# Rebuilding the stage across tokens: turns that accumulate, keys and weights in PSUM, biases on ScalarE

## The chip, the cores and the metric

One Trainium2 chip, one of its cores. The metric is the device time of one execution in microseconds (us), the median of several runs. Names as in the profile: PE is TensorE, DVE is VectorE, ACT is ScalarE, POOL is GpSimd, SP is SyncE.

## The reference, cut to what matters

A decoder of two layers on x of 8 x 256 tokens of 128 features. Layer 0 is attention, cross attention and an expert network; layer 1 is the stage this document is about, then cross attention with relative positions and an expert network. Each part gets the normed x and is added to x. The stage:

```python
def dynamic_conv_tbc(x, dyn_w, dyn_b):          # x: [T,B,C], K = 15 taps, H = 16 heads of 8
    w = jax.nn.softmax((x @ dyn_w.T + dyn_b).reshape(t, b, H, K), axis=-1)
    xpad = jnp.pad(x, ((PAD_L, K - 1 - PAD_L), (0, 0), (0, 0)))
    ...
    for k in range(K):
        out = out + w[..., k:k + 1] * xh[k:k + t]
qkv = x @ in_proj_w.T + in_proj_b
q, k, v = jnp.split(qkv, 3, axis=-1)
q = q * D ** (-0.5)
...
scores = jnp.einsum('ntd,nsd->nts', qh, kh)
attn = jax.nn.softmax(scores, axis=-1)
o = jnp.einsum('nts,nsd->ntd', attn, vh)
...
conv_out = dynamic_conv_tbc(v, dyn_w, dyn_b)
cat = jnp.concatenate([attn_out, conv_out], axis=-1)
return cat @ out_proj_w.T + out_proj_b
```

The first axis of x, of length 8, is the sequence here (T = 8), and the 256 positions are the batch. So for each of 256 positions and 16 heads there is an 8 by 8 score matrix over inner size 8, and a convolution with 15 taps over a sequence of 8.

## The kernel before

The phases follow one another; each ends with all engines meeting. `across_phase` (L1553 to L1992) is the stage. x lies in SBUF as 16 tiles of 128 positions by 128 features; tile 2t + half holds token t (of 8) of one half of the positions. Every engine runs its instructions in the order in which they are written, and waits on counting semaphores; no planner is involved.

Front. DVE takes statistics of the tiles in four chunks of four tiles (`norm_stats`, L779 and L782), POOL the inverse roots (first chunk, then the other three), DVE writes the normed tiles (L1784), PE turns each chunk (`norm_turn`, L808) and ACT copies it out of PSUM (`norm_copy`, L814), so that xnT has features on partitions. PE then makes, for each tile m of 16, q, k and v at once (`into`, L1912: 384 columns), which DVE copies with the bias to the SBUF tile qkv (`projected`, L1792). Separately v is made once more with features on partitions (`v_into`, L1925, 512 columns, bias by ACT at L1729), since the tap logits need it so (L1942); DVE adds their bias (`tap_logits`, L1798). PE does the first projections of chunk 0 while POOL takes the roots of the other chunks.

Taps. For each half: maximum on DVE (L1804), subtraction on POOL (L1679), exponential on ACT (L1742), sum and reciprocal on DVE (L1809, L1811), product on POOL (L1686).

Main loop. The 16 pairs (half, t), numbered m, form four groups of four. For each m DVE multiplies the query of token t with the keys of all 8 tokens (`scores`, L1825, 1024 elements per partition, both operands in SBUF) and adds up over the 8 features of a head (L1827); four of the sixteen products, the odd m of the second half, are made by POOL (L1716). Per group DVE subtracts the maximum (`less_max`, L1835, L1838), ACT exponentiates (L1754), DVE sums (`weight_sum`, L1845, L1847). DVE multiplies weights with values (`weigh`, L1855) and POOL taps with values (`convolve`, L1699). PE adds both up over the 8 tokens: eight matmuls with the identity as the stationary operand and the product as the moving one, accumulated in PSUM (`add_up`, L1955). DVE divides by the sum (`normalise`, L1864) and ACT copies the convolution (L1748) into cat, PE turns cat (L1967), ACT copies it (L1761), PE multiplies by the output weights (L1975), and DVE adds the result to x (`residual`, L1876). DVE and PE run scores of group g, weighing of group g - 1 and outputs of group g - 2 interleaved.

Of the kernel before, what the change touches and what calls it, by code (L numbers as in the profile page):

```python
# [18 lines left out]
P = 128  # L19
# [1532 lines left out]

def across_phase(nc, name, x_all, ident, w_in, b_in, w_dyn, b_dyn, w_out, b_out):  # L1553
# [7 lines left out]
    with ExitStack() as ctx:  # L1561
# [11 lines left out]
        bin_b = sb("bin_b", [P, 3 * D])  # L1573
# [4 lines left out]
        qkv = [sb(f"qkv{i}", [P, T, 3 * D]) for i in range(2)]  # L1578
        vT = sb("vT", [P, TILES * P])
        bv = sb("bv", [P, 1])  # L1580
# [3 lines left out]
        score = [sb(f"score{i}", [P, T, T, H]) for i in range(2)]  # L1584
        astat = [sb(f"astat{i}", [P, T, 1, H]) for i in range(2)]
        arec = [sb(f"arec{i}", [P, T, H, 1]) for i in range(2)]
        product = [sb(f"product{i}", [P, T, D]) for i in range(2)]
        wproduct = [sb(f"wproduct{i}", [P, T, D]) for i in range(2)]
        pproduct = [sb(f"pproduct{i}", [P, T, D]) for i in range(2)]
        cproduct = [sb(f"cproduct{i}", [P, T, D]) for i in range(2)]  # L1590
        cat = [sb(f"cat{i}", [P, T, 2, D]) for i in range(2)]
        catT = [sb(f"catT{i}", [P, 2, P]) for i in range(2)]

        inP = [ps(f"inP{i}", [P, 3 * D]) for i in range(2)]

        by_t = [t[:, :].rearrange("p (t d) -> p t d", d=D) for t in n.turnP]
        attP = [ps("attP", [P, T // 2, D])[:, :, :], by_t[0]]
        convP = [ps("convP", [P, T // 2, D])[:, :, :], by_t[1]]
        catP = [ps("catP", [P, 2, P])[:, :, :], inP[0][:, 0:2 * P].rearrange("p (c d) -> p c d", d=P)]
        outP = [ps("outP", [P, D])[:, :], inP[1][:, 0:D]]  # L1600
# [3 lines left out]
        s_in_mm = sem("s_in_mm")  # L1604
        s_qkv = sem("s_qkv")
        s_vT_mm = sem("s_vT_mm")
        s_vT = sem("s_vT")
# [9 lines left out]
        s_pprod = sem("s_pprod")  # L1617
        s_score = sem("s_score")
        s_amax = sem("s_amax")
        s_aexp = sem("s_aexp")  # L1620
        s_asum = sem("s_asum")
        s_arec = sem("s_arec")
        s_weigh = sem("s_weigh")
        s_att = sem("s_att")
        s_attn = sem("s_attn")
        s_cprod = sem("s_cprod")
        s_conv = sem("s_conv")
        s_convn = sem("s_convn")
        s_cat_mm = sem("s_cat_mm")
        s_cat = sem("s_cat")  # L1630
# [3 lines left out]
        HT = T // 2  # L1634
        GROUPS = 2 * HALVES

        def pooled(m):

            return (m - T) // 2 if m >= T and m % 2 else None

        def group(g):
            half, j = divmod(g, 2)
            return half, range(HT * j, HT * (j + 1))

        def outD(m):

            return n.turnP[m % 2][:, 0:H * TAPS]
# [426 lines left out]
```

## Time and profile before

| | us |
|---|---|
| time before, median of 3 runs | 933.67 (931.93 to 935.02) |
| the profiled execution's own time | 934.61 |
| span of the profile | 932.9 |
| busy: PE / DVE / ACT / POOL | 731.6 / 607.8 / 389.3 / 439.7 |

The span is what the profile covers of its execution. Rows of the timeline give start, duration, engine, line, operation, tile written <- tiles read, shapes and count, and in brackets the idle time before and who ended it. The duration of an instruction includes its latency; successive instructions of an engine can overlap a little. Of a PE matmul each record is one pass. The granted clock is a share of 2.4 GHz: 0.50 is 1.2 GHz.

### The profile page before, as it was taken

The page shows a single profiled execution, that of the slowest core. Times are in us where ns is not written, and L with a number is a line of the kernel's source. Part 1 is how long each engine was busy: PE and PEld are TensorE (multiplying, and loading weights), DVE is VectorE, ACT ScalarE, POOL GpSimd, SP SyncE. Part 2 cuts the span into 40 slices and gives each one's busy share as a digit, 9 for nine tenths or more (in the row PEclk, how much of TensorE's full clock was granted, in tenths as well). Part 3 has the DMA queues.
Part 4 walks back from the last instruction along what each step waited for, and adds up shares of the span by engine and source line. Part 5 has one row for each costly group of instructions (what it writes and reads, how often), then busy time and mean ns, then how long its engine had stood idle before and what let it go on. Part 6 is the DMA issues. An engine that isn't in the chain of part 4 may idle for free. (4 is left out here: it accounts for less than half of the span.)

```text
span 932.9 us, 16722 instructions
## 1 busy us (share of the span) xinstructions
PE 731.6 (78%) x5744; PEld 537.4 (58%) x5744; DVE 607.8 (65%) x1324; ACT 389.3 (42%) x838; POOL 439.7 (47%) x500
## 2 busy tenths in 40 slices
PE   1689999999997389999608367794789999539972
PEld 1356666666664288888505267793356665229751
DVE  5787888888882572545365999754477876354553
ACT  1147777777766103555302100111147767311430
POOL 4554245554500424777533775613434441161774
PEclk9999999999999577999958687897579999757996
DMA  5323244646410101111230000002736460010113
GB/s 164 108 80 103 80 121 98 131 100 149 104 36 2 46 1 33 53 52 53 73 90 1 0 1 1 1 1 48 169 103 150 106 138 3 4 46 1 53 52 118
DMA packets 73007, 62.29 MB, mean 67 GB/s; under 512 B 9786, under 2 KB 64890, under 8 KB 72762
## 3 DMA queue, kind: packets, MB, share of 16 engines
q1 hardware_dynamic: 68958, 53.09, 23.0%
q0 software_dynamic: 3968, 8.13, 2.8%
q8 instruction: 49, 0.80, 0.4%
q14 instruction: 32, 0.26, 0.1%
HBM read 34.59 MB, written 26.18 MB: 65 GB/s over the span
## 5 line engine op out<-in xcount | busy, mean ns | idle before, releaser
L580 DVE TENSOR_REDUCE self_cross_mx<-self_cross_maxP 128x2 f32<-128x512 f32 x256 | 166.7, 702 | 45.9 <-PE self_cross_maxP L664 45.1
L497 ACT ACTIVATE self_cross_prob<-self_cross_scoresP 128x512 f32<-128x512 f32 x256 | 139.2, 604 | 25.9 <-PE self_cross_scoresP L686 24.9
L664 PE MATMUL self_cross_maxP<-stackK,stackQ 96*128 96x256 bf16 x512 | 103.3, 287 | 3.4 <-DVE self_cross_mx L580 2.3
L580 DVE TENSOR_REDUCE relative_mx<-relative_maxP 128x2 f32<-128x512 f32 x128 | 82.9, 685 | 33.3 <-PE relative_maxP L664 32.5
L686 PE MATMUL self_cross_scoresP<-stackQ,stackK 98*128 98x256 bf16 x512 | 98.0, 275 | 2.7 <-DMA stackQ<-self_cross_mparts 2.6
L497 ACT ACTIVATE relative_prob<-relative_scoresP 128x512 f32<-128x512 f32 x128 | 69.4, 601 | 17.9 <-PE relative_scoresP L686 17.5
L395 POOL TENSOR_TENSOR self_cross_parts<-self_cross_qk,self_cross_parts 128x512 bf16<-128x512 f32 x16 | 18.5, 1156 | 117.6 <-ACT self_cross_parts L475 57.2
L1164 POOL DMA_INDIRECT result_rows<-ffn_y,ffn_put x62 | 61.0, 984 | 21.7 <-issue 16.2
L700 PE MATMUL self_cross_outP<-self_cross_prob,Vp 128*32 128x256 f32 x1024 | 68.5, 385 | 1.4 <-ACT self_cross_prob L497 1.2
L1392 DVE TENSOR_TENSOR ffn_hlo<-ffn_hTP,ffn_hhi 128x512 fp32r<-128x512 f32 (+1 forms) x62 | 36.5, 589 | 46.3 <-ACT ffn_hhi L1226 46.3
L686 PEld LDWEIGHTS self_cross_scoresP<-stackQ,stackK 98*128 98x128 bf16 x512 | 44.6, 99 | 35.0 <-ACT self_cross_prob L497 14.4
L664 PEld LDWEIGHTS self_cross_maxP<-stackK,stackQ 96*128 96x128 bf16 x512 | 45.0, 101 | 28.9 <-DVE self_cross_mx L580 22.3
L664 PE MATMUL relative_maxP<-stackK,stackQ 96*128 96x256 bf16 x256 | 54.4, 301 | 4.2 <-DVE relative_mx L580 2.1
L1522 PE MATMUL ffn_yP<-experts_down,ffn_hhi 128*128 x202 | 54.6, 342 | 0.7 <-DVE ffn_hlo L1392 0.6
L686 PE MATMUL relative_scoresP<-stackQ,stackK 98*128 98x256 bf16 x256 | 49.1, 278 | 4.0 <-DMA stackQ<-relative_mparts 3.9
L1699 POOL TENSOR_TENSOR across_cproduct<-across_qkv,across_taps 128x1024 f32<-128x1024 f32 x16 | 41.0, 2570 | 22.0 <-PE across_turnP L1955 11.4
L1159 POOL DMA_INDIRECT ffn_xn<-token_rows,ffn_take x39 | 37.8, 970 | 20.7 <-issue 11.0
L1209 ACT ACTIVATE ffn_xhi<-ffn_xTP 128x128 fp32r<-128x128 f32 x62 | 17.1, 277 | 66.7 <-PE ffn_xTP L1484 66.2
L1523 PE MATMUL ffn_yP<-experts_down,ffn_hlo 128*128 x202 | 44.6, 221 | 0.0
L700 PEld LDWEIGHTS self_cross_outP<-self_cross_prob,Vp 128*32 128x32 f32 x1024 | 26.8, 109 | 26.2 <-issue 10.5
L1103 POOL MEMSET ffn_power<- 128x16 f32 x2 | 0.2, 114 | 82.7 <-POOLq L57 82.7
L1522 PEld LDWEIGHTS ffn_yP<-experts_down,ffn_hhi 128*128 128x128 f32 x202 | 38.1, 188 | 1.3 <-issue 1.3
(337 smaller groups left out, 1793.0 us busy)
## 6 DMA issues: line engine op xcount, KB each, us to landing
stackQ<-part_scratch SPq DMA_DIRECT2D x48, 192.0 KB, 3.4
part_scratch<-self_cross_parts SPq DMA_DIRECT2D x32, 192.0 KB, 2.4
stackK<-part_scratch SPq DMA_DIRECT2D x32, 192.0 KB, 4.6
part_scratch<-self_cross_parts SPq DMA_DIRECT2D x32, 128.0 KB, 2.1
self_cross_raw<-experts SPq DMA_DIRECT2D x8, 512.0 KB, 3.7
ffn_rows<-result_rows SPq DMA_DIRECT2D x12, 256.0 KB, 3.9
part_scratch<-relative_parts SPq DMA_DIRECT2D x16, 192.0 KB, 2.9
relative_raw<-experts SPq DMA_DIRECT2D x8, 384.0 KB, 3.1
```

What stands on the lines that cost most here:

```text
L395: eng.tensor_tensor(parts[:, 1, :, :], qk32[:, :, :], parts[:, 0, :, :], ALU.subtract).then_inc(s_part, 1)
L497: act.activation(prob[q % 2][:, m % QUAD, :, :].rearrange("p b c -> p (b c)"), scoresP[m % SBANKS][:, :, :].rearrange("p b c -> p (b c)"), ...
L580: dve.tensor_reduce(mx[v % 2][:, :, k:k + 1], maxP[m % 2][:, :, :], AX.X, ALU.max).then_inc(s_max, 1)
L664: ins = pe.matmul(maxP[m % 2][:, c, :], stackQ[v % STACKS][0:ROWS_MAX, k, c * P:(c + 1) * P], stackK[v % STACKS][0:ROWS_MAX, head_of(v, k) ...
L686: ins = pe.matmul(scoresP[m % SBANKS][:, c, :], stackK[v % STACKS][:, head_of(v, k), c * P:(c + 1) * P], stackQ[v % STACKS][:, k, :], star ...
L700: ins = pe.matmul(outP[32 * g:32 * g + 32, k % 2, :], Vp[v % VBUFS][:, c, at:at + 32], prob[k % 2][:, g, c, :], start=(c == 0), stop=(c == ...
L1159: pool.indirect_dma_start(xg[i % GATHERS], None, xtab, bass.IndirectOffsetOnAxis(ap=take[:, i:i + 1], axis=0)).then_inc(s_gather[i % GATHE ...
L1164: pool.indirect_dma_start(ytab, bass.IndirectOffsetOnAxis(ap=put[:, i:i + 1], axis=0), y[i % YBUFS][:, :], None)\
L1392: dve.tensor_tensor(hlo[i % 2][:, :], hTP[i % 2][:, 0:n_down * P], hhi[i % 2][:, :].bitcast(F32), ALU.subtract)\
L1522: pe.matmul(dst[:, 0:2 * P], hhi[i % 2][:, cols], both, start=(k == 0), stop=False, skip_group_check=True)
L1523: ins = pe.matmul(dst[:, 0:P], hlo[i % 2][:, cols], hi, start=False, stop=(gated and k == n_down - 1), skip_group_check=True)
L1699: pool.tensor_tensor(cproduct[m % 2][:, :, :].rearrange("p s (h d) -> p s h d", d=HD), qkv[half][:, :, 2 * D:].rearrange("p s (h d) -> p s ...
```

## The change

The main loop's score products all go to DVE. Keys are no longer copied to SBUF token by token: q, k and v are all made with features on partitions, four chunks of 512 columns each (`project`), and ACT adds the biases while it copies them to SBUF (`projected`, one bias per partition, so three small bias DMAs take the place of two). PE turns q and v back (`turn_back`), ACT copies them to SBUF; k is turned into PSUM (`keys`), one half of the positions at a time, and stays there as an operand of the products. Scores and weights also live in PSUM, two buffers of one group. The weights are divided by their sum before they are used, not the result after. An add-up is eight turns (is_transpose) that accumulate, with the product as the stationary operand and the identity as the moving one, so that the sum comes out turned, and one ACT copy per group takes it to catT; cat and its turns are gone. Output and residual are per group. attP and convP have one buffer each. The order in DVE's and ACT's programs changes with it.

```diff
-        inP = [ps(f"inP{i}", [P, 3 * D]) for i in range(2)]
...
+        keyP = ps("keyP", [P, T, D])
+        weightP = [ps(f"weightP{i}", [P, HT, T, H]) for i in range(2)]
+        attP = ps("attP", [P, HT * P])
+        convP = ps("convP", [P, HT * P])
+        outP = n.turnP
+        projP = [attP[:, :], convP[:, :], weightP[0][:, :, :, :].rearrange("p a b c -> p (a b c)")]
+        backP = weightP[1][:, :, :, :].rearrange("p a b c -> p (a b c)")
...   # POOL
-                        pool.tensor_tensor(pproduct[pooled(m) % 2][:, :, :], q, qkv[half][:, :, D:2 * D], ALU.mult)\
-                            .then_inc(s_pprod, 1)
...   # ACT
+            norm_copy(act, n, 0)
+            act.wait_ge(s_w, 128)
+            norm_copy(act, n, 1)
+            for c in range(CHUNKS):
+                projected(c, 2)
+                if c + 2 < CHUNKS:
+                    norm_copy(act, n, c + 2)
+                projected(c, 0)
+                projected(c, 1)
+                turned_back(c, 0)
+                turned_back(c, 1)
             tap_exp(0)
+            act.wait_ge(s_key, 2)
             tap_exp(1)
+            for g in range(GROUPS + 1):
+                if g < GROUPS:
+                    score_exp(g)
...
+                    convolved(g)
+                if g >= 1:
+                    weighed(g - 1)
...   # DVE
             def scores(m):
+                if m % T == 0:
+                    dve.wait_ge(s_back, 2 * CHUNKS)
+                    dve.wait_ge(s_key, 2 * (half + 1))
...
+                q = qS[:, t, half:half + 1, :].to_broadcast([P, T, D])
+                dve.tensor_tensor(src[:, :, :], keyP[:, :, :], q, ALU.mult).then_inc(s_prod, 1)
+                dve.wait_ge(s_prod, m + 1)
+                dve.tensor_reduce(weightP[g % 2][:, m % HT, :, :], src[:, :, :].rearrange("p s (h d) -> p s h d", d=HD),
...
+            def normalise(g):
+                dve.wait_ge(s_aexp, g + 1)
+                dve.tensor_reduce(rec[:, :, 0, :].rearrange("p t (h o) -> p t h o", o=1), by_source, AX.X, ALU.add).then_inc(s_asum, 1)
...
+                dve.tensor_tensor(weightP[g % 2][:, :, :, :], weightP[g % 2][:, :, :, :],
+                                  rec[:, :, :, :].to_broadcast([P, HT, T, H]), ALU.mult).then_inc(s_anorm, 1)
...   # weigh: weights from PSUM, values from SBUF
+                                  w.to_broadcast([P, T, H, HD]),
+                                  vS[:, :, half, :].rearrange("p s (h d) -> p s h d", d=HD), ALU.mult).then_inc(s_weigh, 1)
...
+            for i in range(TILES):
+                tap_logits(i)
+            tap_max(0)
+            scores(0)
             tap_sum(0)
             tap_max(1)
+            scores(1)
+            for g in range(GROUPS + 1):
                 for t in range(HT):
+                    m = HT * g + t
+                    if g < GROUPS and m >= 2:
+                        scores(m)
+                    if g >= 1 and t == 0:
+                        normalise(g - 1)
+                    if g >= 1:
+                        weigh(HT * (g - 1) + t)
+                    if g == 0 and t == 2:
+                        tap_sum(1)
                     if g >= 2 and t == 2:
                         residual(g - 2)
                 if g < GROUPS:
                     less_max(g)
+            residual(GROUPS - 1)
...   # PE
+            def keys(half):
+                if half == 0:
+                    pe.wait_ge(s_proj[1], CHUNKS)
+                    pe.wait_ge(s_dyn, TILES)
+                else:
+                    pe.wait_ge(s_prod, T)
+                for s in range(T):
+                    at = (HALVES * s + half) * P
+                    ins = pe.transpose(keyP[:, s, :], kT[:, at:at + P], ident[:, :])
...
+            norm_turn(pe, n, 1, lambda i: xn[1][:, i, :], ident)
+            for c in range(CHUNKS):
+                pe.wait_ge(n.s_xnT, c + 1)
+                project(c, 2)
+                project(c, 0)
+                project(c, 1)
+                if c + 2 < CHUNKS:
+                    norm_turn(pe, n, c + 2, lambda i: xn[c % 2][:, i, :], ident)
+                turn_back(c, 0)
+                dyn(CT * c)
+                dyn(CT * c + 1)
+                turn_back(c, 1)
+                dyn(CT * c + 2)
+                dyn(CT * c + 3)
+            keys(0)
...   # add_up
-                    ins = pe.matmul(dst[g % 2][:, m % HT, :], ident[:, :], product[m % 2][:, s, :],
-                                    start=(s == 0), stop=(s == T - 1))
+                    ins = pe.matmul(dst[:, (m % HT) * P:(m % HT + 1) * P], product[m % 2][:, s, :], ident[:, :],
+                                    is_transpose=True, start=(s == 0), stop=(s == T - 1))
...
+            for g in range(GROUPS + 1):
+                if g == 2:
+                    keys(1)
                 for t in range(HT):
+                    if 1 <= g:
+                        add_up(attP, wproduct, s_weigh, HT * (g - 1) + t, s_att, s_attT)
                     if g < GROUPS:
+                        add_up(convP, cproduct, s_cprod, HT * g + t, s_conv, s_convT)
                     if g >= 2 and t == 1:
+                        output(g - 2)
+            output(GROUPS - 1)
```

`turn_back(c, 0)` turns v of chunk c as soon as v is projected; `turn_back(c, 1)` turns q into the same PSUM bank and waits until ACT has copied v out. `dyn(i)` is the tap product of tile i as before. `output(g)` is eight matmuls into one bank.

## Rows read from the trace of the kernel before

**Rows 1.** Stretches: us, PE, PEld, DVE, ACT, POOL busy, granted clock, DMA share, GB/s

```profile
502.00:510.00 8.00, 8.00 (x29) 5.32 (x28) 5.41 (x13) 2.66 (x3) 0.00 (x0) 1.00 0.01 2
524.10:549.60 25.50, 10.15 (x64) 9.65 (x64) 25.23 (x16) 3.03 (x3) 20.73 (x7) 0.70 0.00 1
600.00:630.50 30.50, 28.18 (x222) 27.32 (x223) 20.79 (x26) 4.08 (x10) 4.87 (x3) 0.90 0.00 1
```

**Rows 2.** Timeline, DVE: second group's first product, first residual, the last residual

```profile
545.16 1.16 DVE L1825 TENSOR_TENSOR across_product<-across_qkv 128x1024 f32<-128x1024 f32 x1
...
588.14 0.29 DVE L1876 TENSOR_TENSOR x_all<-across_outP,x_all 128x128 f32<-128x128 f32 x1 [5.44 <-PE across_outP L1975]
...
637.24 0.29 DVE L1876 TENSOR_TENSOR x_all<-across_inP,x_all 128x128 f32<-128x128 f32 x1 [0.38 <-PE across_inP L1975]
```

**Rows 3.** Groups by line and shape, the stage: busy, mean ns, idle before

```profile
L1855 DVE TENSOR_TENSOR across_wproduct<-across_qkv,across_score 128x1024 f32<-128x1024 f32 x16 | 25.0, 1564 | 0.6 <-PE across_turnP L1955 0.6
L1825 DVE TENSOR_TENSOR across_product<-across_qkv 128x1024 f32<-128x1024 f32 x12 | 24.0, 2003 | 0.0
...
L1838 DVE TENSOR_TENSOR across_score<-across_score,across_astat 128x512 f32<-128x512 f32 x4 | 6.8, 1690 | 0.1
...
L1845 DVE TENSOR_REDUCE across_arec<-across_score 128x64 f32<-128x512 f32 x4 | 4.1, 1029 | 0.0
...
L1864 DVE TENSOR_TENSOR across_cat<-across_attP,across_arec 128x512 f32<-128x512 f32 x2 | 1.4, 676 | 0.0
```

**Rows 4.** Timeline, DVE, a stretch in which POOL runs nothing

```profile
604.45 1.21 DVE L1825 TENSOR_TENSOR across_product<-across_qkv 128x1024 f32<-128x1024 f32 x1
605.70 1.22 DVE L1827 TENSOR_REDUCE across_score<-across_product 128x128 f32<-128x1024 f32 x1
606.84 1.22 DVE L1855 TENSOR_TENSOR across_wproduct<-across_qkv,across_score 128x1024 f32<-128x1024 f32 x1
```

**Rows 5.** Timeline: DVE reading PSUM beside a POOL instruction

```profile
512.34 3.47 POOL L1679 TENSOR_TENSOR across_taps<-across_taps,across_tstat 128x1920 f32<-128x1920 f32 x1 [10.82 <-DVE across_tstat L1804]
...
513.73 0.55 DVE L1792 TENSOR_TENSOR across_qkv<-across_inP,across_bin_b 128x384 f32<-128x384 f32 x1
```

**Rows 6.** Timeline of the front: projections, turn, taps

```profile
492.04 1.88 PE L1925 MATMUL across_attP<-across_xnT,across_win 128*128 128x512 f32 x2
...
494.84 0.66 PE L808 MATMUL across_turnP<-ident,across_xn 128*128 128x128 f32 x4 [0.92 <-DVE across_xn L1784]
...
502.03 1.02 PE L1925 MATMUL across_attP<-across_xnT,across_win 128*128 128x512 f32 x2
...
502.89 0.57 PE L1942 MATMUL across_turnP<-across_wdyn,across_vT 128*128 128x240 f32 x2
...
503.09 0.69 ACT L1729 ACTIVATE across_vT<-across_attP,across_bv 128x512 f32<-128x512 f32 x1 [2.88 <-PE across_attP L1925]
...
515.84 1.80 ACT L1742 ACTIVATE across_taps<-across_taps 128x1920 f32<-128x1920 f32 x1 [7.81 <-POOL across_taps L1679]
...
519.06 2.14 DVE L1809 TENSOR_REDUCE across_trec<-across_taps 128x128 f32<-128x1920 f32 x1
...
522.11 2.10 DVE L1804 TENSOR_REDUCE across_tstat<-across_taps 128x128 f32<-128x1920 f32 x1
```

**Rows 7.** Timeline, PE: turns of the identity, an add-up, loads of an output product

```profile
329.55 6.40 PE L1444 MATMUL ffn_yP<-ident 128*128 128x128 f32 x40
...
336.82 4.13 PE L1444 MATMUL ffn_yP<-ident 128*128 128x128 f32 x36
...
590.01 1.95 PE L1955 MATMUL across_turnP<-across_wproduct,ident 128*128 128x128 f32 x16
...
626.37 0.52 PEld L1975 LDWEIGHTS across_outP<-across_wout,across_catT 128*128 128x128 f32 x4 [0.49 <-ACT across_catT L1761]
```

**Rows 8.** Stretches, PE alone: us, busy, granted clock, DMA share, GB/s

```profile
331.50:332.50 1.00, 1.00 (x6) 0.50 0.00 0
...
333.50:335.50 2.00, 2.00 (x21) 1.00 0.00 0
```

More of the change, by code:

```diff
@@ L1691, in convolve @@
                 pool.wait_ge(s_taps, half + 1)
-                pool.wait_ge(s_qkv, T * (half + 1))
+                pool.wait_ge(s_back, 2 * CHUNKS)
                 tap = taps[half][:, :, :].rearrange("p (t h) k -> p t h k", h=H)
-                for t in ts:
+                for t in range(ts.start, ts.stop):
                     m = half * T + t
@@ L1885, in _ @@
+                if g == 0:
+                    dve.wait_ge(s_xb, 1)
+                xt = x_all[:, :, :].rearrange("p (t o) d -> p t o d", o=HALVES)[:, ts, half, :]
+                dve.tensor_tensor(xt, outP[g % 2][:, :].rearrange("p (t d) -> p t d", d=D), xt, ALU.add).then_inc(s_x, 1)
+            for i in range(TILES):
+                tap_logits(i)
+            tap_max(0)
+            scores(0)
             tap_sum(0)
             tap_max(1)
-            for g in range(GROUPS + 2):
+            scores(1)
@@ L1946, in _, with project, turn_back @@
-            pe.wait_ge(s_dyn, HALVES * T)
+            def project(c, k):
+                if c >= 1:
+                    pe.wait_ge(s_proj[k], c)
+                pe.matmul(projP[k], win[:, k * D:(k + 1) * D], n.xnT[:, c * CN:(c + 1) * CN], start=True, stop=True)\
+                    .then_inc(s_proj_mm[k], 1)
+            def turn_back(c, k):
+                src = vT if k == 0 else qT
+                pe.wait_ge(s_proj[2 if k == 0 else 0], c + 1)
+                if 2 * c + k >= 1:
+                    pe.wait_ge(s_back, 2 * c + k)
+                for i in range(CT):
+                    at = (CT * c + i) * P
+                    ins = pe.transpose(backP[:, i * P:(i + 1) * P], src[:, at:at + P], ident[:, :])
+                ins.then_inc(s_back_mm, 1)
@@ L1978, in outputs, with output @@
-            def outputs(ms):
-                turn(ms[0])
-                for m in ms:
-                    if m + 1 in ms:
-                        turn(m + 1)
-                    output(m)
-            for g in range(GROUPS + 2):
+            def output(g):
+                pe.wait_ge(s_attT, g + 1)
+                pe.wait_ge(s_convT, g + 1)
+                if g >= 2:
+                    pe.wait_ge(s_x, g - 1)
+                for t in range(HT):
+                    for c in range(2):
+                        ins = pe.matmul(outP[g % 2][:, t * D:(t + 1) * D], catT[g % 2][:, c, t * P:(t + 1) * P], wout[:, c, :],
+                                        start=(c == 0), stop=(c == 1))
+                ins.then_inc(s_out_mm, 1)
```

288 lines of the change are left out of this document (90 added, 198 removed).

## The prediction

> **What bounds the kernel now.** The chain of waits that ended last lies wholly in the final expert stage, so it says nothing of the stage that changes. I read that stage instead by stretches, then by groups of lines, then in order of time. In the stretches [rows 1] the reader is to see that from 524.1 to 549.6 us VectorE is busy 25.23 of 25.5 us beside a GpSimd that is busy 20.73, while TensorE has 10.15; from 600 to 630.5 TensorE has 28.18 of 30.5 and VectorE 20.79. So VectorE is the bound in the first half of the main loop, and VectorE and TensorE wait for each other in the second: at 588.14 VectorE had sat idle 5.44 us until a first output product came [rows 2]. VectorE stands at 545.16 in front of the first score product of the second group, all tap sums done, and the last residual ends at 637.24 + 0.29 = 637.53 [rows 2]. These 92.4 us are the main loop; the next phase starts behind it, so what it gains goes off the span one for one.
>
> The groups [rows 3] show why VectorE is full: its products with two SBUF operands take 2.00 us (scores), 1.56 (weighing) and 1.69 (512 elements, less the maximum) on average. In a stretch in which GpSimd runs nothing the same product takes 1.21, the weighing 1.22, the reduction 1.22, and starts follow 1.25 and 1.14 us apart [rows 4]. An operation with one operand in PSUM does not stretch: 128x384 takes 0.55 at 513.73, in the middle of GpSimd's subtraction of 3.47 us [rows 5].
>
> **Part 1: score products and weighing fed from PSUM.** The 12 score products on VectorE become 16, GpSimd's four being added. By elements, a PSUM-fed product is bounded below by the quiet 1.21 [rows 4] and above by 2.00 [rows 3]; from 0.55 at 384 and 0.68 at 512 (the normalisation out of PSUM [rows 3, 5]) the slope of about 1 ns per element gives 1.2 at 1024, the value I take, since it is also a PSUM-fed row that lies beside GpSimd. A weighing costs 1.2 likewise (ends 1.2 and 1.56), a reduction stays 1.22. One m of scores and weighing is then 1.25 + 1.14 + 1.14 = 3.55 us. Less-max: one strided reduction 1.03 [rows 3] and a subtraction, now fed from PSUM, 0.68: 1.7. Normalising now stands ahead of the weighing: reduction 1.03, reciprocal 0.55 (for twice the elements 519.06 to 522.11 leaves 0.9 beside the reduction of 2.14 [rows 6]; half of it and a fixed part, an estimate), product 0.68: 2.3. No row shows a strided read in PSUM: ends 0.68 (a plain read of 512) and 1.03 each; I take 1.03, the same access in SBUF. Eight of them make 2.8 us of gain at most. Writes of VectorE to PSUM show in no row either; I take the SBUF price, and a tenth of a microsecond more on 24 of them would be 2.4. The residual is one 128x512 instead of four: 0.65.
>
> **Part 2: add-ups as accumulating turns.** An add-up is now 16 records, 1.95 us at full clock [rows 7]; it becomes eight turns. A turn costs 0.11 at full clock (36 in 4.13 us less the tail, at 336.82 [rows 7]), so 0.9 per add-up, and twice that, 1.8, at half clock (estimate; a projection takes 1.02 and 1.88 [rows 6]). Upper end, if accumulating turns went in two passes: 1.95, as now. Two add-ups per m ask 1.8 to 3.6 of the 4.7 us that VectorE takes per m, so TensorE bounds nothing by its sum; it shows only where VectorE waits for it. GpSimd loses its four score products and starts its convolutions at 540.3; from group 1 on their add-ups stand behind the weighings' in TensorE's order, so it keeps VectorE's pace and sets nothing.
>
> **Part 3: the front.** win's projections become 12 of 512 columns, 0.86 from start to start at full clock, 1.72 at half (502.03 to 502.89, and 1.88 at 492.04 less its tail [rows 6]). TensorE no longer projects while GpSimd works on the roots: its turn of chunk 1 at 494.84 now stands ahead of every projection. One more bias DMA on SP's queue is issued some 10 us before anything needs it: nothing. The walk: turn of chunk 1 at half clock to 495.74; three projections, the clock rising near 499.5 (my choice; it rose likewise within the run of turns that began at 329.55 [rows 7, 8]), to 500.2; turn of chunk 2, 0.45 and 0.2 of tail, 500.85; ScalarE's four passes in its order (normed copy, q, k, v back), 0.6 apart (0.69 long [rows 6], less the 0.08 of overlap that successive instructions show in rows 4), 503.25; the q turns that wait for this 0.45, two tap products 0.41 each, 504.5. Chunk 1: 3 x 0.86 + 0.45 + 0.2 + 2.4 + 0.45 + 0.82 = 6.9, 511.4. Chunks 2 and 3 without a norm turn: 2.58 + 0.14 + 0.7 + 0.6 + 0.45 + 0.82 = 5.3 each, 522.0; the last tap logits on VectorE end at 522.5. Before they were done at 519.06, and by 524.2 so were both maxima and the first sum [rows 6]; now all tap work of both halves lies behind 522.5. VectorE: tap maximum 2.1, score 0 2.4: 527.05. GpSimd's subtraction 3.47 from 524.7 and ScalarE's exponential 1.80 end at 530.1, so VectorE idles 3.1; tap sum 3.05, maximum 2.1, scores 1 and 2 4.8: 540.1. GpSimd's next two passes (3.47 each from 533.2) and the exponential end at 542.1: idle 2.0; tap sum 3.05, score 3 2.4, less-max 1.7: 549.3 [rows 5, 6]. Against 545.16, the new kernel is 4.1 late here.
>
> **Part 4: the loop from 549.3.** Group 1: 4 x 3.55 + 2.3 + 1.7 = 18.2, then a new wait: the keys of the second half are turned into the same PSUM tile only after the group's last product, and on TensorE they stand behind two add-ups. At full clock 0.9 + 0.9 + 1.05 after the last weighing, less the 1.7 of less-max: 1.15; at half clock 1.8 + 1.8 + 2.0 - 1.7 = 4.0. Behind VectorE's wait all scores are queued. Middle 2.6: 570.1. Groups 2 and 3: 18.2 + 0.65 for the residual, and its wait: between weighing 5 and the residual TensorE has two add-ups and an output of 16 records at 0.13 (0.52 for four [rows 7]), together 4.3 or 7.4, VectorE 3.55 of its own; 0.75 or 3.9, middle 2.3; 21.15 each: 612.4. Last group: 0.75 for the exponential, 2.3, three weighings 3.4, the same wait without scores 2.2 to 5, residual 0.65, last weighing 1.2: 624.4. Tail: add-up, copy, output, residual, 4.9 at full and 7.3 at half clock; 6.1: 630.5. The stage ends 7.0 earlier.
>
> I take the middle of the two clocks because TensorE's work is halved, so that the loop resembles the stretch of 524.1 to 549.6, with 10.15 of 25.5 us busy and 0.70 granted [rows 1].
>
> A rule speaks against that. The Trainium skill, page "TensorE: Matmul & The Clock Gate", section "Part 4: PE-mode transpose", says that the full clock does not engage for turns, as they do not count as matmul work. The rows say otherwise: with nothing but turns since 329.55 the granted clock is 0.50 until 332.5 and 1.00 from 333.5 [rows 7, 8]. By the rule the loop would run at half clock throughout; by the row it can rise.
>
> **The sum.** The profiled execution took 934.61 (span 932.9 and 1.7 around it), 0.94 over the median 933.67. 934.61 - 7.0 = 927.6, which against the median is 926.7; I say 927.
>
> **Rivals.** First, TensorE stays at full clock in the loop and strided reads in PSUM are cheap: ends of the walk 1.45 + 2 x 1.6 + 1.4 + 1.2 = 7.2 earlier, 2.8 more for the reductions: gain 14 to 17, about 918. For it: in 600 to 630.5 the clock was 0.90; against: TensorE then was nearly always busy [rows 1].
> Second, the loop stays at half clock, as TensorE's halved work leaves gaps: every wait at its upper end, 7.3 later than the middle: 934, no change. For it: 0.70 in the stretch with the most gaps [rows 1]; against: at half clock an m asks 3.6 of 4.7 us, which closes the gaps again. The rule of the Trainium skill quoted above would give the same time.
> Third, slower: the front falls back to half clock. Place: the chunk loop, where TensorE waits for ScalarE once per chunk. Price: projections +2.6 per chunk, turns +0.9 (+0.45 without a norm turn), tap products +0.8 to 1.6: 2.4 + 4.3 + 5 + 5 = 16.7, net +9.7: 943. It decides from 500 us on; against it, TensorE in 502 to 510 was granted 1.00 [rows 1], though busy without a gap; the new chunk leaves 1.4 of 6.9 open.
> Fourth, the change does not free VectorE: PSUM-fed operations are stretched by GpSimd after all, 16 x 0.8 + 16 x 0.34 = 18, net +11: 945. Against it rows 5.
>
> **Chances.** Forecast 0.50 (its own range 922 to 931), first rival 0.17, second 0.19, third 0.09, fourth 0.05. Faster by over 0.3% (2.8 us, about what a measurement of this kernel can tell from no change): 0.66, taking from the forecast its weakest edge; within: 0.20; slower: 0.14. The range 917 to 935 holds the first three.
>
> **What would show it.** Right: score products and weighings at 1.2 beside a busy GpSimd; add-ups of eight records at 0.9 to 1.8; the last tap logits near 522.5; VectorE idle about 3 and 2 us in front of the tap sums, and at the first score of the second half; stage end near 630. Wrong: products near 2 us, accumulating turns in two passes, a chunk of the front over 8 us, or a granted clock of 0.5 through the front or the loop.

## The result, and the profile after

The changed kernel takes 919.74 us, median of 4 runs (919.28 to 920.75); the kernel before took 932.88 in the same comparison (4 runs). The ratio is 0.9853, 95% interval 0.9832 to 0.9874: 13.1 us faster, where the forecast was 6 to 7. Of the two profiled executions the changed one has a span of 917.6 and a time of 919.28.

From its first norm statistics to its last residual the stage takes 140.1 us (481.35 to 621.46) instead of 155.2 [rows 2]. What lies outside it is the same to 0.2 us: 917.6 - 140.1 = 777.5 after, 932.9 - 155.2 = 777.7 before. So the profiles lose 15.1 us, all inside the stage; the medians 13.1, because the profiled execution of before was 1.7 above its own median (934.61 against 932.88) and that of the changed kernel 0.5 below. In the eleven kernels below the untouched rest takes 773.9 to 777.2, so a time can be off by some 3 us with nothing changed. The stage's own front varies too: up to the end of the last tap logits it takes 40.3 here and 40.5 to 41.0 in the six kernels below whose edits lie behind it (e1, e2, e3, e6, e8, e9), whose third projection takes 1.28 to 1.72 us instead of 1.02. I therefore read each edit by its stage first, where the edit lies behind the tap logits by the stage from there on, and by its time last.

The changed kernel's stage in six stretches: front, tap work, the four groups of the loop (columns as in [rows 1]).

```profile
481.30:521.60 40.30, 25.73 (x104) 16.34 (x104) 15.48 (x64) 15.15 (x25) 10.00 (x14) 0.79 0.07 17
521.60:548.10 26.50, 6.40 (x34) 5.18 (x35) 21.05 (x17) 4.29 (x3) 19.06 (x8) 0.61 0.00 1
548.10:567.30 19.20, 12.20 (x80) 11.01 (x78) 17.27 (x19) 2.71 (x5) 14.59 (x7) 0.82 0.00 0
567.30:585.80 18.50, 10.16 (x75) 9.77 (x76) 17.85 (x19) 0.14 (x1) 7.59 (x4) 0.82 0.00 1
585.80:605.40 19.60, 12.03 (x78) 11.41 (x76) 17.94 (x19) 1.68 (x4) 6.40 (x3) 0.79 0.00 0
605.40:621.50 16.10, 11.81 (x76) 10.69 (x74) 8.04 (x9) 2.26 (x4) 0.00 (x0) 0.83 0.00 1
```

VectorE (the third busy column) has 17.3 to 17.9 of some 19 us in each full group. TensorE has 10 to 12, at a mean granted clock of 0.79 to 0.82, and no longer sets the second half as it did [rows 1].

The changed kernel's groups of the stage (busy, mean ns, idle before):

```profile
L1695 POOL TENSOR_TENSOR across_cproduct<-across_vS,across_taps 128x1024 f32<-128x1024 f32 x16 | 33.9, 2131 | 23.6 <-PE across_convP L1948 23.5
...
L1818 DVE TENSOR_REDUCE across_weightP<-across_product 128x128 f32<-128x1024 f32 x16 | 19.7, 1228 | 0.5
L1849 DVE TENSOR_TENSOR across_wproduct<-across_weightP,across_vS 128x1024 f32<-128x1024 f32 x16 | 19.4, 1218 | 0.3 <-PE across_attP L1948 0.2
L1816 DVE TENSOR_TENSOR across_product<-across_keyP,across_qS 128x1024 f32<-128x1024 f32 x16 | 19.4, 1212 | 1.7 <-PE across_keyP L1919 1.7
...
L1827 DVE TENSOR_TENSOR across_weightP<-across_weightP,across_astat 128x512 f32<-128x512 f32 x4 | 2.8, 700 | 0.1
L1859 DVE TENSOR_TENSOR x_all<-across_turnP,x_all 128x512 f32<-128x512 f32 x4 | 2.8, 692 | 8.8 <-PE across_turnP L1959 8.8
...
L1835 DVE TENSOR_REDUCE across_arec<-across_weightP 128x64 f32<-128x512 f32 x4 | 2.7, 684 | 0.6 <-ACT across_weightP L1742 0.6
L1824 DVE TENSOR_REDUCE across_astat<-across_weightP 128x64 f32<-128x512 f32 x4 | 2.7, 684 | 0.0
```

Against [rows 3] the reader is to see the score product at 1212 ns instead of 2003, the weighing at 1218 instead of 1564, less-max at 700 instead of 1690, all beside a GpSimd that multiplies for 33.9 us; and both strided reductions at 684, where the same access to SBUF took 1029.

The changed kernel's VectorE in order of time (start, length; idle before in brackets):

```profile
529.21 2.15 DVE L1802 TENSOR_REDUCE across_trec<-across_taps 128x128 f32<-128x1920 f32 x1 [3.02 <-ACT across_taps L1725]
...
541.25 2.15 DVE L1802 TENSOR_REDUCE across_trec<-across_taps 128x128 f32<-128x1920 f32 x1 [2.12 <-ACT across_taps L1725]
...
547.49 0.70 DVE L1827 TENSOR_TENSOR across_weightP<-across_weightP,across_astat 128x512 f32<-128x512 f32 x1
...
567.28 1.22 DVE L1816 TENSOR_TENSOR across_product<-across_keyP,across_qS 128x1024 f32<-128x1024 f32 x1 [1.66 <-PE across_keyP L1919]
...
580.35 0.69 DVE L1859 TENSOR_TENSOR x_all<-across_turnP,x_all 128x512 f32<-128x512 f32 x1 [0.38 <-PE across_turnP L1959]
...
599.82 0.69 DVE L1859 TENSOR_TENSOR x_all<-across_turnP,x_all 128x512 f32<-128x512 f32 x1 [1.34 <-PE across_turnP L1959]
...
608.05 2.36 DVE L1849 TENSOR_TENSOR across_wproduct<-across_weightP,across_vS 128x1024 f32<-128x1024 f32 x2
...
615.02 0.69 DVE L1859 TENSOR_TENSOR x_all<-across_turnP,x_all 128x512 f32<-128x512 f32 x1 [3.20 <-PE across_turnP L1959]
615.63 1.22 DVE L1849 TENSOR_TENSOR across_wproduct<-across_weightP,across_vS 128x1024 f32<-128x1024 f32 x1
...
620.77 0.69 DVE L1859 TENSOR_TENSOR x_all<-across_turnP,x_all 128x512 f32<-128x512 f32 x1 [3.92 <-PE across_turnP L1959]
```

The first less-max ends at 548.19, 66.8 us into the stage; in the kernel before the same place was reached at 545.16 - 482.3 = 62.9 [rows 2]. So the new kernel enters the loop 4.0 late, as forecast (4.1). From there it needs 73.3 us (to 621.46) and not the forecast 81.2. All but 0.1 of the error of the forecast lies in the loop.

### The profile page after: what moved, and what is told of

The parts are those of the page before. It is cut to its first block and busy times, and to the rows that moved or that the text cites. A ratio compares the mean times of both kernels' runs of the same rounds, so it can differ in the third digit from the quotient of the medians.

```text
span 917.6 us, 16153 instructions
## 1 busy us (share of the span) xinstructions
PE 694.0 (76%) x5488; PEld 502.2 (55%) x5488; DVE 582.5 (63%) x1300; ACT 395.3 (43%) x842; POOL 419.5 (46%) x496
## 5 line engine op out<-in xcount | busy, mean ns | idle before, releaser
L497 ACT ACTIVATE self_cross_prob<-self_cross_scoresP 128x512 f32<-128x512 f32 x256 | 139.2, 603 | 26.8 <-PE self_cross_scoresP L686 25.8
L580 DVE TENSOR_REDUCE relative_mx<-relative_maxP 128x2 f32<-128x512 f32 x128 | 82.9, 686 | 33.9 <-PE relative_maxP L664 33.2
L1695 POOL TENSOR_TENSOR across_cproduct<-across_vS,across_taps 128x1024 f32<-128x1024 f32 x16 | 33.9, 2131 | 23.6 <-PE across_convP L1948 23.5
L1948 PE MATMUL across_attP<-ident,across_wproduct 128*128 128x128 f32 x128 | 23.1, 340 | 25.7 <-DVE across_wproduct L1849 25.7
```

The source lines that it names most:

```text
L497: act.activation(prob[q % 2][:, m % QUAD, :, :].rearrange("p b c -> p (b c)"), scoresP[m % SBANKS][:, :, :].rearrange("p b c -> p (b c)"), ...
L580: dve.tensor_reduce(mx[v % 2][:, :, k:k + 1], maxP[m % 2][:, :, :], AX.X, ALU.max).then_inc(s_max, 1)
L1695: pool.tensor_tensor(cproduct[m % 2][:, :, :].rearrange("p s (h d) -> p s h d", d=HD), vS[:, :, half, :].rearrange("p s (h d) -> p s h d", ...
L1948: ins = pe.matmul(dst[:, (m % HT) * P:(m % HT + 1) * P], product[m % 2][:, s, :], ident[:, :], is_transpose=True, start=(s == 0), stop=(s ...
```

## The experiments

Each is one edit to the changed kernel, e4 to the kernel before; e10 joins three. The edits are shown shortened to the lines that matter. "Rest" is the profiled span less the stage, "behind taps" the part of the stage from the end of the last tap logits on; both, like the stage, come from one profiled execution.

| kernel | time, us (runs) | ratio to before, 95% interval | stage | behind taps | rest |
|---|---|---|---|---|---|
| before | 932.88 (4) | 1 | 155.2 | 118.4 | 777.7 |
| changed | 919.74 (4) | 0.9853 (0.9832 to 0.9874) | 140.1 | 99.9 | 777.5 |
| e1 keys read from SBUF | 923.12 (4) | 0.9885 (0.9855 to 0.9914) | 145.1 | 104.5 | 776.5 |
| e2 weights kept in SBUF | 929.90 (10) | 0.9960 (0.9940 to 0.9981) | 149.7 | 108.7 | 776.6 |
| e3 add-ups as ordinary products | 929.14 (7) | 0.9955 (0.9934 to 0.9976) | 150.7 | 109.9 | 773.9 |
| e4 before, GpSimd short | 924.09 (4) | 0.9901 (0.9874 to 0.9928) | 146.8 | 109.8 | 774.9 |
| e5 changed, GpSimd short | 919.58 (4) | 0.9862 (0.9846 to 0.9877) | 141.0 | 98.9 | 776.6 |
| e6 extra turns on TensorE | 917.26 (5) | 0.9833 (0.9816 to 0.9849) | 140.8 | 99.8 | 774.7 |
| e7 first chunk projected early | 912.75 (4) | 0.9788 (0.9773 to 0.9803) | 134.8 | 99.8 | 775.3 |
| e8 scores ahead of tap sums | 913.57 (4) | 0.9796 (0.9781 to 0.9811) | 136.1 | 95.2 | 775.7 |
| e9 last residual order | 916.31 (5) | 0.9825 (0.9806 to 0.9843) | 139.3 | 98.3 | 775.2 |
| e10 e7, e8 and e9 together | 906.33 (5) | 0.9708 (0.9689 to 0.9727) | 128.6 | 93.7 | 777.2 |
| e11 reductions from SBUF | 920.16 (5) | 0.9859 (0.9834 to 0.9884) | 142.2 | 101.4 | 776.7 |

Theory A: VectorE was held up by GpSimd wherever it read two SBUF operands, and feeding it from PSUM is the gain. Theory B: the gain comes from TensorE's halved add-ups.

**e1, keys copied to SBUF** by ScalarE, the second half's ahead of the loop.

```
-  tensor_tensor(src, keyP, q, ALU.mult)
+  tensor_tensor(src, keyS[half], q, ALU.mult)     # keyS: copy by ScalarE
-  if g == 2: keys(1)                               # now ahead of the loop
```

> The changed kernel (919.7 us) with the keys copied to SBUF by ScalarE, both halves ahead of the loop, so that all 16 score products read two SBUF operands; the wait for the second half's keys (1.66 us) goes. Theory A (VectorE gained by not being stretched beside GpSimd): the products rise from 1.21 us to 1.5 to 2.0 while GpSimd convolves; 16 x 0.3 to 0.8, less 1.7: 923 to 930. Rival B (the gain was TensorE's halved add-ups; VectorE had slack): products may stretch but the time stays at 918 to 920.5.

Measured 923.12, stage +4.9 over the changed kernel's. In the groups of the stage:

```profile
L1697 POOL TENSOR_TENSOR across_cproduct<-across_vS,across_taps 128x1024 f32<-128x1024 f32 x16 | 40.5, 2543 | 19.9 <-PE across_convP L1954 19.9
L1821 DVE TENSOR_TENSOR across_product<-across_keyS,across_qS 128x1024 f32<-128x1024 f32 x16 | 31.7, 1984 | 0.2 <-ACT across_keyS L1762 0.2
```

The product is back at 1984 ns and GpSimd's own at 2543 instead of 2131: each holds up the other. That is 31.7 - 19.4 = 12.3 us more on VectorE, but only 4.9 on the stage, since the waits shrink: the two tap sums no longer wait (5.1 us before), the keys wait is 0.2 instead of 1.7. A slower instruction in front of a wait is partly paid by the wait. The low end of A.

**e2, weights in SBUF.**

```
-  weightP[g % 2]
+  weightS[g % 2]      # same shape, SBUF; scores, less-max, exponential, normalise, weigh
```

> The changed kernel with scores and weights in SBUF tiles, keys still in PSUM. A: the eight reductions over source tokens go from 0.68 back to 1.03 (+2.8), and weighing (1.22), less-max (0.70) and normalising (0.70) stretch beside GpSimd again, by 0.2 to 0.35 x 16 and up to 1 x 8: together +7 to +14, 927 to 934. B: only the reductions show, +3 at most: 920 to 922.7.

Measured 929.90, stage +9.6. Its VectorE groups:

```profile
L1850 DVE TENSOR_TENSOR across_wproduct<-across_weightS,across_vS 128x1024 f32<-128x1024 f32 x16 | 22.2, 1394 | 1.2 <-PE across_attP L1949 1.1
...
L1828 DVE TENSOR_TENSOR across_weightS<-across_weightS,across_astat 128x512 f32<-128x512 f32 x4 | 6.0, 1506 | 0.1
...
L1825 DVE TENSOR_REDUCE across_astat<-across_weightS 128x64 f32<-128x512 f32 x4 | 4.1, 1022 | 0.0
L1836 DVE TENSOR_REDUCE across_arec<-across_weightS 128x64 f32<-128x512 f32 x4 | 4.0, 1000 | 0.7 <-ACT across_weightS L1743 0.7
```

Weighing 16 x 0.18, less-max 4 x 0.81, reductions 8 x 0.33: 2.8 + 3.2 + 2.6 = 8.6 on VectorE. As A, but for the normalising, which A let stretch as well and which stayed at 0.69. The reductions at 1.0 are not GpSimd's doing: in e4, where it has little to do, the same two groups take 1024 and 1030 ns. The strided read itself is dearer in SBUF (e11 tests that alone).

**e3, add-ups without the turn mode** (two passes per turn, as in the kernel before).

```
-  pe.matmul(dst, ..., is_transpose=True, start=(s == 0), stop=(s == T - 1))
+  pe.matmul(dst, ..., start=(s == 0), stop=(s == T - 1))
```

> The changed kernel with ordinary matmuls in place of the accumulating turns in all 32 add-ups (same operands, two passes each, 16 records for 8). TensorE then needs 3.9 us per m at full clock where VectorE needs 3.5. A: TensorE just overtakes VectorE; the waits for keys, outputs and the tail grow by 1 to 2 us each: +4 to +9, 924 to 929. B: most of the 13 us comes back: 930 or more.

Measured 929.14 (three runs at 926.3 to 927.0, four at 929.1 to 930.5), just above A's range and below B's; stage +10.6, behind the taps +10.0. VectorE in time, its waits for TensorE:

```profile
568.89 1.22 DVE L1816 TENSOR_TENSOR across_product<-across_keyP,across_qS 128x1024 f32<-128x1024 f32 x1 [3.71 <-PE across_keyP L1919]
586.54 0.69 DVE L1859 TENSOR_TENSOR x_all<-across_turnP,x_all 128x512 f32<-128x512 f32 x1 [4.96 <-PE across_turnP L1959]
608.39 0.69 DVE L1859 TENSOR_TENSOR x_all<-across_turnP,x_all 128x512 f32<-128x512 f32 x1 [3.73 <-PE across_turnP L1959]
```

These are about the half-clock ends of the forecast's waits (4.0 and 3.9; the second is 1 us above), got by doubling TensorE's work instead of halving its clock. The products stay at 1.21, and the kernel is some 4 us faster than before and no more: without the halved add-ups most of what VectorE saves turns into waits. A and B are not rivals: two passes cost 10.6, and SBUF operands with the turn mode kept cost 4.9 and 9.6 (e1, e2), together more than the 15.1 gained. No run leaves out both PSUM feeds, and none takes apart the rest of the change (GpSimd's four products given to VectorE, the order, one residual per group), so how the 15.1 divides is not shown.

**e4 and e5, GpSimd's convolution product cut to one source token of eight**, in the kernel before and in the changed one.

```
-  pool.tensor_tensor(cproduct[m % 2][:, :, :], ..., T - 1 - t:2 * T - 1 - t, ...)
+  pool.tensor_tensor(cproduct[m % 2][:, 0:1, :], ..., T - 1 - t:T - t, ...)
```

> The kernel before (932.9 us) with GpSimd's 16 convolution products cut to one source token of eight (128 of 1024 elements; the other seven are left at zero, so 7/8 of the convolution is left out); its four score products stay. A: VectorE's products fall from 2.0 to about 1.25 and weighings from 1.56 to 1.22, and the time by 7 to 14 us, until TensorE binds: 919 to 926. B: TensorE binds already, at most 3 us: 930 to 933.

> The changed kernel with GpSimd's 16 convolution products cut to one source token of eight (7/8 of the convolution left out), as was done to the kernel before. A: VectorE no longer depends on GpSimd's traffic, so its products stay at 1.21 us and the time within 1.5 us of 919.7 (the convolution's add-ups stand in TensorE's order behind the weighings' anyway). B' (GpSimd still costs VectorE or TensorE something in the loop): 916 or less.

e4: 924.09, stage 146.8, 8.4 less than before, the time that A expected. In its groups:

```profile
L1859 DVE TENSOR_TENSOR across_wproduct<-across_qkv,across_score 128x1024 f32<-128x1024 f32 x16 | 23.4, 1462 | 0.6 <-PE across_turnP L1959 0.6
L1829 DVE TENSOR_TENSOR across_product<-across_qkv 128x1024 f32<-128x1024 f32 x12 | 18.2, 1521 | 0.0
```

The means fell less than A expected (1.25 and 1.22), as GpSimd still has its tap passes and four score products: beside these single products take up to 3.23, elsewhere mostly 1.21.

e5: 919.58, its product at 1210 ns, as A expected. Its stage is 0.9 longer: the front, in which GpSimd zeroes two tiles as well, takes 1.9 more, and what follows 1.0 less. That 1.0 is not VectorE's: the last group's third output took 1.95 at the upper clock instead of 3.02 at the lower, so its residual waited 1.56 instead of 3.20. So a quieter GpSimd is worth 8.4 us to the old kernel and shortens none of VectorE's products in the new one: what GpSimd took from VectorE is part of what the change gives back.

The Trainium skill, page "SBUF — State Buffer", section "Who interferes with whom", says that a VectorE instruction with two inputs in SBUF contends with a GpSimd instruction that reads SBUF, over a port pair that they share, and that, outside certain faster modes, one with at most one SBUF input does not. The rows agree: with two SBUF operands a product takes 2.00 on average beside GpSimd and 1.21 in its absence [rows 3, 4]; with one in PSUM it takes 1.21 beside a busy GpSimd and beside a quiet one (e5).

**e6, TensorE kept busy** by idle turns ahead of the weighings' add-ups (40 in front of a group's first, 6 in front of the others).

```
+  for _ in range((40 if m % HT == 0 else 6) if dst is attP else 0):
+      pe.transpose(dst block, ident, ident)
   pe.wait_ge(ready, m + 1)
```

> The changed kernel with filler turns of the identity on TensorE ahead of each weighing's add-up (40 for the first of a group, 6 for the others, written to columns that the add-up then overwrites), so that the clock does not fall in the pauses (0.82 granted in the loop now). A: VectorE's waits for TensorE come late in a group, where the clock is already up, so full clock is worth 0.5 to 2 us: 917.5 to 919.5. B (the clock costs the loop as the prediction priced it, a middle between full and half clock at every wait): 3 us or more, 916.5 or less. If the fillers come in the way of add-ups: over 920.

Measured 917.26, stage 140.8. VectorE in time:

```profile
581.16 0.69 DVE L1859 TENSOR_TENSOR x_all<-across_turnP,x_all 128x512 f32<-128x512 f32 x1 [0.33 <-PE across_turnP L1961]
599.60 0.69 DVE L1859 TENSOR_TENSOR x_all<-across_turnP,x_all 128x512 f32<-128x512 f32 x1 [0.33 <-PE across_turnP L1961]
...
612.57 1.23 DVE L1849 TENSOR_TENSOR across_wproduct<-across_weightP,across_vS 128x1024 f32<-128x1024 f32 x1 [2.39 <-PE across_attP L1950]
```

The two residual waits go to 0.33 each (0.38 and 1.34 without), 1.1 less, and the waits for the keys and at the end stay (1.66, and 3.97 for 3.92). In the last group the idle turns come in the way: a weighing waits 2.39 behind them, and from the group's first weighing to the end of the stage it takes 14.5 instead of 13.4. So by stage nothing is gained; the time, 0.2 below A's range, has its gain in the rest. B is out: of the waits that the prediction priced, the higher clock gave back 1.1 us. What the low clock costs in the last group this run does not show.

**e7, the first chunk's projections and their copies ahead of the second chunk's turn.**

```
-  norm_turn(pe, n, 1, ...)                  # TensorE: ahead of the chunk loop
+  if c == 0: norm_turn(pe, n, 1, ...)       # behind the chunk's three projections
```

> The changed kernel with chunk 0's three projections (and their three copies on ScalarE) moved ahead of the turn of chunk 1, into the stretch in which TensorE waits for GpSimd's roots. If the front is on the path in full, as the walk has it: chunk 1 starts some 5 us earlier, 914 to 916. Rival: the projections move, but the front then waits for the normed tiles or for ScalarE, and 2 us or less come out: 917.5 to 919.5.

Measured 912.75, below the 914 expected, with a rest 2.2 shorter; stage -5.3. The last tap logits end 35.0 us into the stage instead of 40.3, and what follows takes the same 99.8. The front is on the path one for one.

**e8, scores 1 to 3 and the first less-max ahead of the tap sums.**

```
   scores(0)
+  scores(1)
   tap_sum(0)
   tap_max(1)
-  scores(1)
+  scores(2); scores(3); less_max(0); tap_sum(1)
```

> The changed kernel with scores 1 to 3 and the first less-max moved ahead of the two tap sums, into VectorE's idle times of 3.0 and 2.1 us. If VectorE's order is the path: 3.5 to 4 us earlier, 915.5 to 916.5. Rival: GpSimd's tap passes and convolutions are next, since they do not move, and at least half is given back in waits for add-ups behind them: 917.5 to 919.5.

Measured 913.57, stage -4.1, behind the taps -4.7, more than expected: the two idle times of 3.02 and 2.12 shrink to 0.64 and 0.66 (3.8 in all), and nothing takes their place.

**e9, the last group's third output behind the last add-up, its residual behind the last weighing.**

```
-  if g >= 2 and t == 1: output(g - 2)
+  if g >= 2 and t == (1 if g < GROUPS else HT - 1): output(g - 2)
```

> The changed kernel with one order altered: in the last group the third output block and its residual are issued behind the last add-up and the last weighing, instead of ahead of them. Theory (the order at the end of the stage lies on the path): in the profile of the changed kernel VectorE idles 3.20 us at 615.02 for the third residual and only then does the last weighing, whose add-up, copy and output end the stage 4.6 us later. With the weighing first, about 2.7 us of that idle time goes: 917.0 (916 to 918), stage 137.5 us instead of 140.1. Rival (TensorE's own sum sets the end, since the outputs still have to be done one behind the other): stage 139.5 or more, 919 to 920.5.

Measured 916.31, which the theory expected; the stage is 139.3, only 0.8 shorter, near the rival's 139.5. VectorE in time:

```profile
608.69 2.36 DVE L1849 TENSOR_TENSOR across_wproduct<-across_weightP,across_vS 128x1024 f32<-128x1024 f32 x2
...
612.72 1.22 DVE L1849 TENSOR_TENSOR across_wproduct<-across_weightP,across_vS 128x1024 f32<-128x1024 f32 x1 [0.26 <-PE across_attP L1948]
617.51 0.69 DVE L1859 TENSOR_TENSOR x_all<-across_turnP,x_all 128x512 f32<-128x512 f32 x1 [3.57 <-PE across_turnP L1959]
...
619.30 0.69 DVE L1859 TENSOR_TENSOR x_all<-across_turnP,x_all 128x512 f32<-128x512 f32 x1 [1.09 <-PE across_turnP L1959]
```

The stage's length hides what the edit did: the front, which it leaves as it is, came out 0.7 longer (41.0), and two residual waits ahead of it 0.55 longer together (0.74 and 1.53). At its own place, from the last group's first weighing to the end of the stage, it takes 619.99 - 608.69 = 11.3 instead of 621.46 - 608.05 = 13.4: 2.1 less. With the old order that stretch takes 13.0 to 13.4 in e1, e2, e7, e8 and e11 too, and with the new one 11.2 in e10. So the theory holds for some 2 of its 2.7 us, and the rival, which leaves 0.6 at most, is out. The last weighing starts 4.0 behind the first instead of 7.6; part of that comes back in the wait of 3.57, as TensorE has two add-ups and two outputs to do either way. The rest was 2.3 shorter, where nothing was edited.

**e10, the orders of e7, e8 and e9 together.**

> The changed kernel with three orders altered together: the projections of the first chunk ahead of the turn of the second, scores 1 to 3 and the first less-max ahead of the tap sums, and the end of the last group as in the run that changes that alone. Theory (they lie at three different places of one chain through VectorE, so they add up): 5.3 (front) + 4.1 (tap sums) + 2.7 (end) = 12.1 us, stage 128 us instead of 140.1, 906 to 909. Rival (what is gained ahead of the loop is given back in it, as the loop then runs up against GpSimd's convolutions, which begin no earlier than their tap passes end): stage 131 or more, 910 to 913.

Measured 906.33, stage 128.6, 11.5 less, where the theory had 12.1: the parts add up, 5.3 in the front (e7) and 4.7 and 1.6 behind the taps (e8, e9), 11.6. This is the fastest version, 26.8 us under the kernel before.

**e11, the two strided reductions from a constant tile in SBUF.**

```
-  by_source = weightP[g % 2].rearrange("p t s h -> p t h s")
+  by_source = flatS.rearrange("p t s h -> p t h s")
```

> The changed kernel with its eight strided reductions (the largest score and the sum over the source tokens) reading a constant tile of the same shape in SBUF instead of the weights in PSUM; the maxima and sums of the scores themselves are left out by that, everything else is done as before. Theory (the strided read is cheap because it is in PSUM, and it lies on VectorE's path): the two reduction groups at 1.02 us instead of 0.684, 8 x 0.34 = 2.7, less the one that stands in front of the keys' wait and eats into its 1.66 instead: +2.4 us, stage 142.5 (142 to 143) instead of 140.1, 922 (920.5 to 923.5). Rival 1 (the price is the same wherever the operand lies, and 0.684 comes from something else in the new order): reductions below 0.75, stage within 0.5, 919 to 920.5. Rival 2 (dearer reductions, but hidden in the waits for residuals and keys): reductions at 1.02, stage below 141.2.

Measured 920.16, stage 142.2 (+2.1). Its groups, and its VectorE in time:

```profile
L1829 DVE TENSOR_REDUCE across_astat<-across_flatS 128x64 f32<-128x512 f32 x4 | 4.1, 1024 | 0.0
L1840 DVE TENSOR_REDUCE across_arec<-across_flatS 128x64 f32<-128x512 f32 x4 | 4.0, 1000 | 0.6 <-ACT across_weightP L1745 0.6
```

```profile
569.53 1.23 DVE L1819 TENSOR_TENSOR across_product<-across_keyP,across_qS 128x1024 f32<-128x1024 f32 x1 [1.30 <-PE across_keyP L1924]
...
602.47 0.69 DVE L1864 TENSOR_TENSOR x_all<-across_turnP,x_all 128x512 f32<-128x512 f32 x1 [0.82 <-PE across_turnP L1964]
...
618.15 0.69 DVE L1864 TENSOR_TENSOR x_all<-across_turnP,x_all 128x512 f32<-128x512 f32 x1 [2.30 <-PE across_turnP L1964]
```

1.0 against 0.684 with the operand in SBUF and constant; in e2, with the real values in SBUF, it is the same 1.00 to 1.02: the price belongs to the place. As the reductions did go to 1.0, rival 1 is out, though the time lies in its band. The stage fits the theory, but 0.6 of its 2.1 lies in the front; behind the taps it is 1.5, between the theory's 2.4 and rival 2. In the loop the dearer reductions cost 74.5 - 73.3 = 1.2 of their 2.4 us (seven, 0.34 each): the keys' wait falls by 0.4, the three residual waits in the loop by 0.1, 0.5 and 0.9, and a weighing in the last group waits 0.7 longer. The residual waits move by as much between kernels that leave the reductions alone (below), so the 1.2 is rough.

## Why the prediction was right in direction and wrong in size

**Right: what bounds, and Part 1.** Products, weighings, their reductions, less-max and the residual came within 0.05 us of the prices taken (1.2, 1.2, 1.22, 0.68, 0.65), and e4 with e5 shows that the reason was the right one. Part 2 held too: an add-up is eight records, 1.04 to 1.12 long at the upper clock and up to 1.97 at the lower (0.9 and 1.8 taken, from start to start). The fourth rival (PSUM-fed operations stretched) is out by the 1212 and 1218 ns.

**Right: Part 3, the front.** The last tap logits were forecast 40.2 us into the stage and came at 40.3; the chunks were forecast at 6.9 and 5.3, and start 6.87 and 5.37 apart; the tap sums wait 3.02 and 2.12 (3.1 and 2.0). The clock in the front rose within the first projections, so the third rival did not come in. That the end fits to 0.1 is partly luck: the moment of the rise was chosen, and in the six kernels named above the same point comes 0.3 to 0.7 later. e7 shows that what the front cost was real: it can be bought back.

**Wrong: Part 4, the waits.** The step that failed is "Middle 2.6" for the keys, "0.75 or 3.9, middle 2.3" for the residuals, and 6.1 for the tail: each wait was priced between full and half clock. Measured: keys 1.66; residuals 0.38, 1.34 and, in the last group, 3.20 (forecast 2.2 to 5); tail from the last weighing's end, 616.85, to 621.46: 4.6. Less than the middles by 0.9 + 1.9 + 1.0 + 0.4 + 1.5 = 5.7 us. It is not one lucky execution: the keys wait 1.66 in e5 to e10 as well, and the first two residual waits are 0.33 to 1.58 in all ten kernels with accumulating turns. (The residual's ends were added up wrongly besides: two add-ups of 0.9 and 16 records at 0.13 make 3.9, and twice that 7.8, not 4.3 and 7.4; less 3.55 that is 0.35 and 4.2, with the same middle. The 0.33 is the first of these.)

The mean clock was a little above what I took (0.79 to 0.83 granted, against a middle of 0.75). The mean is not what a wait sees. The changed kernel's TensorE alone (us, busy, instructions, granted clock), a stretch in which it does nothing but turns:

```profile
552.00:554.00 2.00, 0.20 (x1) 0.69 0.00 0
554.00:556.00 2.00, 2.00 (x11) 0.50 0.00 0
556.00:558.00 2.00, 2.00 (x10) 0.50 0.00 0
558.00:560.00 2.00, 2.00 (x14) 0.60 0.00 0
560.00:562.00 2.00, 1.53 (x15) 1.00 0.00 0
```

and add-ups and outputs of the second, third and last group:

```profile
573.09 1.94 PE L1948 MATMUL across_attP<-ident,across_wproduct 128*128 128x128 f32 x8 [5.90 <-DVE across_wproduct L1849]
...
576.53 1.12 PE L1948 MATMUL across_attP<-ident,across_wproduct 128*128 128x128 f32 x8
...
578.36 1.95 PE L1959 MATMUL across_turnP<-across_wout,across_catT 128*128 128x128 f32 x16
...
595.03 1.95 PE L1948 MATMUL across_attP<-ident,across_wproduct 128*128 128x128 f32 x8
...
611.97 3.02 PE L1959 MATMUL across_turnP<-across_wout,across_catT 128*128 128x128 f32 x16
```

Before the first add-ups of the first three groups TensorE stands still while VectorE does a score, normalises and weighs (5.90 idle at 573.09), and these add-ups run at the lower level, 1.2 GHz: 1.94 for eight records. Behind them the clock is at the upper level, 2.4 GHz: 1.12 for the same. The keys and the first residual's output come behind that, wholly at the upper level: 16 records at 1.95. At the second residual one add-up just in front was still slow (1.95 at 595.03), and the wait is 1.34. The slow add-ups lie early, where they cost nothing: two at half clock ask 3.5 us, and VectorE takes 3.5 per m. The last group is the exception: there the clock fell in the midst of TensorE's work, the third output took 3.02 at a granted clock of 0.50 (612 to 614), and its residual waited 3.20, near the 3.6 forecast; no row shows why it fell. The prediction had the main point in hand (it argues, against its second rival, that at half clock "an m asks 3.6 of 4.7 us, which closes the gaps again") and did not carry it to the place of each wait.

By the rule quoted in the prediction, the Trainium skill's on the turn mode (page "TensorE: Matmul & The Clock Gate", section "Part 4: PE-mode transpose"), these stretches would have stayed at the lower level; the rows above, with nothing but turns, are at 1.00 from 560. The second rival, half clock throughout, falls by the same rows.

**Wrong: the price of the strided reduction.** "I take 1.03, the same access in SBUF" measured 0.684, the cheap end. Seven in the loop make 2.4 us on VectorE; by e11 some 1.2 of them are on the path, the rest would have been hidden in waits that are there anyway.

Together 5.7 + 2.4 = 8.1, against 81.2 - 73.3 = 7.9 missing. By e11 some 1.2 of the 7.9 goes to the reductions, and the other 6.7 to waits that are shorter than forecast even with reductions at the price forecast; the division is good to about a microsecond.

So the prices of the first rival nearly held (918; full-clock waits, cheap strided reads), though not its reason: TensorE did not stay at full clock, it was there at most of the places where VectorE waits. The sum was made against a stage end 7.0 earlier; it was 15.1 by profile, of which 13.1 is seen in the medians.

## What to carry to other kernels

Price a wait by the clock at its place in the order, not by the mean of its stage: here the slow add-ups were mostly the first of a group, and most of what VectorE waited for came later. An operand of a VectorE product moved to PSUM is worth what GpSimd was taking, but only as far as TensorE can keep up. Read an edit at its own place: in e9 the time had 2.3 us from parts that nobody touched, and even the stage hid more than half of the edit's 2 us behind a front and waits ahead of it that had come out longer.

## What was not expected of the hardware

- A strided reduction (128x512 to 128x64) takes VectorE 0.684 us out of PSUM and 1.00 to 1.03 out of SBUF, beside a busy GpSimd (before) and beside one with little to do (e4). The changed kernel's other instructions that read 512 elements out of PSUM cost the same 0.69 to 0.70.
- Eight turns that accumulate onto one another in PSUM take 1.04 to 1.12 us at the upper clock, little more than half of the 1.95 that 16 records of ordinary products take [rows 7].
- With turns alone on TensorE the granted clock went from 0.50 (554 to 558 us) to 1.00 (from 560); so it did in the kernel before [rows 7, 8].
- GpSimd is slowed too when VectorE reads two SBUF operands: its product took 2.13 beside PSUM-fed work and 2.54 in e1.
